# Turning the expert activations at the end of the next step instead of in its middle

**Profile.** The page is one execution under the profiler, slowest core; times in us unless marked ns, Lnnn a source line. Parts: engine busy times, 40 slices in busy tenths (PEclk is TensorE's granted clock), DMA queues, the critical chain, the costliest instruction groups (busy, mean ns, idle before and its releaser), DMA issues.

```text
span 757.5 us, 13450 instructions
## 1 busy us (share of the span) xinstructions
PE 602.5 (80%) x3716; PEld 513.4 (68%) x3725; DVE 454.9 (60%) x1123; ACT 358.6 (47%) x800; POOL 410.3 (54%) x452
## 2 busy tenths in 40 slices
PE   2881459999999996389997899635999999999700
PEld 2881348888888885267776699624888888888600
DVE  4558966655555553477771398693655555565356
ACT  3884424454545554277774144332454555445400
POOL 2447365777777755178887100005577777776400
PEclk9999999999999999599998599755999999999955
DMA  9665032322323221534421343212222333232189
GB/s 330 204 223 143 8 98 79 99 91 96 97 97 100 96 81 37 166 118 135 149 82 45 98 153 126 70 1 70 71 92 91 97 95 103 88 99 84 50 297 368
DMA packets 51592, 87.59 MB, mean 116 GB/s; under 512 B 15587, under 2 KB 31001, under 8 KB 51044
## 3 DMA queue, kind: packets, MB, share of 16 engines
q1 hardware_dynamic: 20898, 43.30, 17.2%
q0 software_dynamic: 13664, 35.42, 15.0%
q10 hardware_dynamic: 16994, 8.44, 3.8%
HBM read 53.58 MB, written 35.39 MB: 117 GB/s over the span
## 4 chain that ended last, share of the span: by engine, by line
PE 59%; POOL 12%; DVE 10%; DMA 7%; issue 6%; ACT 4%; SPq 0%; POOLq 0%; DVEq 0%; ACTq 0%
PE ps L805 14%; PE ps L807 14%; PE ps L806 14%; PE ps L796 10%; POOL aT_lo L508 3%; DMA work<-y_dram 3%; POOL xn_lo L497 3%; PE ps L800 3%; POOL work L504 2%; POOL work L505 2%; DMA xn_dram<-work 2%; PE ps L823 2%; ACT work L550 1%; DVE xs L1319 1%; DVE work L1237 1%
## 5 line engine op out<-in xcount | busy, mean ns | idle before, releaser
L472 POOL DMA_INDIRECT y_dram<-work,sidx x142 | 142.7, 1005 | 79.2 <-issue 43.3
L796 PE MATMUL ps<-cst,work 128*128 128x128 f32 x824 | 135.9, 291 | 45.6 <-ACT work L550 31.5
L464 POOL DMA_INDIRECT work<-xn_dram,gidx x142 | 143.1, 1007 | 46.8 <-issue 37.4
L796 PEld LDWEIGHTS ps<-cst,work 128*128 128x128 f32 x824 | 105.9, 151 | 60.9 <-issue 23.3
L805 PE MATMUL ps<-up_hi,xT_hi 128*128 x284 | 126.0, 444 | 3.8 <-DVE xT_lo L1267 3.8
L806 PE MATMUL ps<-up_lo,xT_hi 128*128 x284 | 113.2, 399 | 0.0
L807 PE MATMUL ps<-up_hi,xT_lo 128*128 x284 | 113.1, 398 | 0.0
L664 ACT ACTIVATE work<-ps,slot_gate 128x256 f32<-128x256 f32 x142 | 59.7, 471 | 98.9 <-PE ps L807 98.9
L655 ACT ACTIVATE work<-ps 128x256 f32<-128x256 f32 x142 | 54.5, 384 | 95.9 <-PE ps L807 95.8
L1264 DVE SCALAR_TENSOR_TENSOR slot_gate<-work,sign,second 128x1 f32<-128x1 f32 x142 | 26.0, 222 | 111.8 <-ACT xT_hi L641 111.8
L1282 DVE TENSOR_SCALAR work<-ps 128x256 f32<-128x256 f32 x142 | 59.6, 420 | 46.1 <-ACT work L655 45.6
(11 more groups left out here) (154 smaller groups left out, 1396.2 us busy)
## 6 DMA issues: line engine op xcount, KB each, us to landing
work<-y_dram SPq DMA_DIRECT2D x32, 512.0 KB, 4.1
xs<-L_attn_x SPq DMA_DIRECT2D x4, 1024.0 KB, 9.6
work<-L_ffn_gate_up_proj SPq DMA_DIRECT2D x8, 512.0 KB
q_dram<-work ACTq DMA_DIRECT2D x16, 256.0 KB, 2.2
work<-q_dram SPq DMA_DIRECT2D x16, 256.0 KB, 2.8
out<-xs SPq DMA_DIRECT2D x16, 256.0 KB, 5.9
xn_dram<-work SPq DMA_DIRECT2D x16, 255.0 KB, 3.6
xn_dram<-work ACTq DMA_DIRECT2D x16, 255.0 KB, 2.2
```

The costliest lines, as they stand in the source:

```text
L464: pool.indirect_dma_start(xg[:, k, u, 1:H + 1], None, xn_dram[n], bass.IndirectOffsetOnAxis(ap=gidx[:, 2 * s + u:2 * s + u + 1], axis=0)). ...
L472: pool.indirect_dma_start(y_dram[n], bass.IndirectOffsetOnAxis(ap=sidx[:, 2 * s + u:2 * s + u + 1], axis=0), ysb[:, k, u, :], None, bounds ...
L796: ins = nc.tensor.transpose(ps[:, bank, k:k + P], src[:, u, c * P:(c + 1) * P], ident)
```

**Timings so far.**

| | us |
|---|---|
| median of 3 runs | 759.61 |
| lowest and highest run | 757.84, 761.31 |
| the profiled execution's own time | 759.34 |
| span of the profile | 757.5 |
| PE busy | 602.5 (80%) |
| DVE busy | 454.9 (60%) |
| ACT busy | 358.6 (47%) |
| POOL busy | 410.3 (54%) |

**Task.**

```python
x = x + 0.5 * _L0_ffn_ref(_layernorm(x), router_weight, gate_up_proj, gate_up_proj_bias, down_proj, down_proj_bias)
x = x + _L0_attn_ref(_layernorm(x), Wq, bq, Wk, bk, Wv, bv, Wo, bo)
x = x + 0.5 * _L0_ffn_ref(_layernorm(x), router_weight, gate_up_proj, ...)

# _L0_ffn_ref, B*S = T tokens, H = I = 256, E = 8, K = 2
logits = x @ router_weight
top_vals, top_idx = jax.lax.top_k(logits, K)
scores = jax.nn.softmax(top_vals, axis=-1)
w = jnp.zeros((T, E), x.dtype).at[jnp.arange(T)[:, None], top_idx].set(scores)
gu = jnp.einsum('th,ehf->tef', x, gate_up_proj) + gate_up_proj_bias
gate = jnp.minimum(gu[..., ::2], LIMIT)
up = jnp.clip(gu[..., 1::2], -LIMIT, LIMIT)
act = (up + 1.0) * (gate * jax.nn.sigmoid(gate * ALPHA))
down = jnp.einsum('tei,eih->teh', act, down_proj) + down_proj_bias
out = jnp.einsum('te,teh->th', w, down)
```

**Change tried.** The three engines' orders within a step are changed together. On TensorE `a_transpose(s - 1)` comes behind `up(s, 1)` and `down(s - 2)` instead of between the two `up` calls. On ScalarE `a_hi(s - 1)` comes behind the second `half_glu` and behind `y_out(s - 2)`. On VectorE `a_lo(s - 1)` comes behind the whole of `activate(s)` instead of between its two `clip` calls. No instruction is added or taken away, and buffers and semaphores stay as they are.

```diff
@@ ScalarE, experts: step(s, d, it)
                     half_glu(s, b, 0)
-                    a_hi(s - 1, 1 - b)
                     if halves(s) == 2:
                         half_glu(s, b, 1)
                     if not (isinstance(s, int) and s < 2):
                         y_out(s - 2, (d + 3) % RING, it - (d == 0))
+                    a_hi(s - 1, 1 - b)
@@ TensorE, experts: step(s, d, it)
                     up(s, b, 0, e[0])
                     if not last:
                         load_names(s + 1, (d + 2) % RING)
-                    a_transpose(s - 1, 1 - b)
                     if halves(s) == 2:
                         up(s, b, 1, e[1])
                     if not (isinstance(s, int) and s < 2):
                         down(s - 2, b, named((d + 3) % RING))
+                    a_transpose(s - 1, 1 - b)
@@ VectorE, experts: step(s, d)
-                    activate(s, b, lambda: a_lo(s - 1, 1 - b))
+                    activate(s, b)
+                    a_lo(s - 1, 1 - b)
```

**Effect.** The edit cost 0.53% of the run time.

| | before | after |
|---|---|---|
| median, us (25 runs each) | 757.74 | 761.81 |
| lowest and highest, us | 755.47, 761.31 | 758.42, 764.60 |
| the profiled execution's own time, us | 759.34 | 760.45 |
| span of the profile, us | 757.5 | 758.6 |

The ratio is 1.0053, 95% interval 1.0041 to 1.0064: the change costs 4.0 us, 3.1 to 4.8. The two profiled executions are only 1.1 us apart, as single ones scatter by several microseconds; so they are read stretch by stretch, and the loops' ends are the place to look.

A forecast was written before the change was run, and what follows sets the result against it. TensorE alone was taken to set the pace through the loop over expert pairs. From 759.6 us, +1.6 us of loop-end waits in two layers less about 0.4 us from merged turns gave +1.2: 760.8 us, 757.8 to 764.0 (8 in 10).

The forecast's parts named there:

- "slower": Whole kernel: time up by more than 0.5%, chance 0.11, against 0.82 within 0.5% and 0.07 faster.
- The steady loop: Loop over expert pairs: TensorE alone sets the pace, 5.33 us a pair; gain at most a few hundredths of a microsecond per pair.
- The worst case of the forecast: Some 70 loop steps: ScalarE's longer run uses up 1.3 us and 0.2 us more; 14 us, 775 us; slower overall 0.11.
- The gain from turning eight tiles in one group: TensorE's turns of the activations, merged with those of the next rows: a gain of about 0.4 us in all.
- The wait of the last pair but one: End of each layer's loop: down products also wait for copy and difference, 0.60 + 0.69 less 0.44; about +0.8 us, two layers +1.6.
- the 0.44 us taken off: End of each layer's loop: the down products ahead begin 0.44 us sooner, which shortens the wait by that much.
- The slack of 1.3 us: Steady step: VectorE's difference ends at 583.1, the down products start at 584.39, so 1.3 us are left.

**Why the prediction was right in range and direction, and too small in size.**

The forecast was 760.8 us, 1.2 us over the 759.6 known then, within 757.8 to 764.0, and as the likeliest case a change of under 0.5%. Measured were 761.81 us and a ratio of 1.0053, 4.0 us. The time lies in the range; the change in time is three times the forecast, and the ratio is just over the bound of 0.5% behind which "slower" began, to which 0.11 had been given (its interval, 1.0041 to 1.0064, lies on both sides of the bound). That the time itself came within 1.0 us is luck in part: the three runs known then put the kernel before at 759.61 us where 25 runs put it at 757.74, and this 1.9 us made up for most of what the forecast of the change lacked.

**The main cause.** The change costs its 4.0 us in the last two of the 35 steps that it touches in each expert layer. There only one tile's up products, and then none, cover the way of the turned activations through ScalarE and VectorE, and TensorE waits for it; behind these waits its clock falls to half for a time. With the changed order put into the last two steps alone the kernel took 762.25 us against 757.4 (ratio 1.0059, 1.0037 to 1.0081); with the order of before in those steps and the changed one in all looped steps it took 757.4 against 757.4 (1.0004, 0.9991 to 1.0017).

**The steady loop gains and loses nothing: right.** The forecast was that TensorE alone sets the pace and that the turned activations would be ready 1.3 us before their down products. The trace shows 1.44 us of slack, 5.32 us for a pair, and 172.2 us from the first down products to those of pair 32 in both kernels. The worst case of the forecast, a chain that eats the slack in each of some 70 steps for 14 us, did not come.

**The gain from turning eight tiles in one group, 0.4 us in all: not there.** A group of eight takes 0.87 us, two groups of four take 0.44 each; over the loop of a layer, from the first down products to the end of those of pair 32, the changed kernel is 0.03 to 0.05 us shorter.

**The wait of the last pair but one: right mechanism, too small.** The forecast said that its down products would wait for the copy and the difference behind the moving of the finished rows, 0.60 + 0.69 us, less 0.44 us because the down products ahead would start sooner, with hand-overs +0.8 us a layer (the three terms alone make 0.85, so the hand-overs were in effect put at nothing). The chain is as told: rows moved from 294.04, copy from 294.76, difference from 295.39, down products at 296.23, 2.19 us from the first to the last where it was 1.08. That is 1.11 us more, a little under 0.60 + 0.69, as the copy starts before the rows are wholly moved. What failed is the 0.44 us taken off. The down products ahead do not start sooner but about 0.12 us later (0.56 - 0.44), as they have a wait of their own now.

**The wait of the pair ahead of that: missed.** The slack of 1.3 us was read in a full step, where two tiles' up products (2.8 us) and the turning of the next rows lie ahead of the down products. The last step has one tile (71 tiles in 36 pairs) and no next rows, so 1.4 us of products and 0.44 us of turns fewer, about 0.4 us more than the 1.44 us of slack that the full step has in the trace. TensorE waits 0.39 us there. The loop's end, from the end of the down products of pair 32 to the start of those of pair 34, is 1.8 us a layer longer at full clock (0.56 + 1.21 and 0.58 + 1.21). Of this some 0.4 us is no loss, as the turning of one pair has merely moved from the loop's start to its end (four turns are 0.44 us). That leaves about 1.35 us a layer where 0.8 was forecast.

**The clock: missed.** The forecast counted every product at full clock. Before, TensorE waits 1.12 and 1.53 us at the loop's end and the granted clock stays 1.00. After, it waits 0.39, 1.79 and 1.32 us, and the granted clock falls in the down products behind the wait of 1.79 us: 1.4 us into them in the first layer (0.51 and 0.50 from there to the end), within their first half microsecond in the second (0.56 over them, then 1.00 again for the last pair). Products of 256 columns then start 0.21 us apart and no longer 0.12. This takes 0.84 us in the first layer and 1.15 in the second. With TensorE kept busy by added products in these waits, the clock stayed at 1.00 and the loop's end took 11.1 and 11.2 us where it took 11.9 and 12.2; the kernel's ratio was 1.0031 (1.0015 to 1.0047), which still touches the 1.0041 to 1.0064 without them, so the size of the clock's part rests on the traces. The same added products in the kernel before gained nothing (1.0010, 0.9998 to 1.0022). The Trainium skill, page "TensorE: Matmul & The Clock Gate", section "HAM oscillation — how this bites in real kernels", tells of a kernel in which waits between short bursts of products throttle the clock to half. The traces with and without the added products agree that waits do this, though the waits here are shorter than those of the page's example. Which of the waits is needed for the fall isn't shown.

**The sum.** Two layers at 1.35 us of waits and 2.0 us of clock in all make 4.7 us, worked out from single traces, against 4.0 (3.1 to 4.8) measured. The forecast had 1.6 - 0.4 = 1.2 us. That the clock fell in every timed run isn't shown, only that it did in both layers of both profiled executions that had these waits.

**What to carry to other kernels.**

In a software pipeline, a move that shortens the distance between producer and consumer has to be costed twice: in the steady step, where the slack may be ample, and in the last steps, where the work that gave the slack has run out, above all when the last step is a partial one. A new wait of one to two microseconds on TensorE can cost more than its length, as the products behind it may run at the lower clock; look at the granted clock of the stretch behind the wait, not only at the wait. And where only the ends lose, keep the order for the loop and give the last steps their own: here that took the whole cost away (757.4 us against 757.4), though it left no gain either, as the loop itself gained nothing.

**What the runs showed of the hardware beyond that.**

The clock's rise at the start of a loop differs from one start to the next though the work is the same: from the first up product to the first matmuls at full rate it took 3.2 us (105.59 to about 108.8) and 5.8 us (522.93 to about 528.7) in the two layers before, 4.8 and 3.2 us after. At half clock such a stretch costs about half its length, so these differences (4.8 - 3.2 and 5.8 - 3.2) are worth about 0.8 and 1.3 us, where the change costs some 2 us a layer. Larger still is what the stretch between the two loops does, which the change leaves as it is: from the last product of the first layer's loop to the first up product of the second's it took 223.4 us before and 221.5 after, and between 221.2 and 223.4 us in the profiled executions of all six kernels, in no order that goes with their loops' ends. These two together are the main reason why the two profiled executions lay only 1.1 us apart.
